# TensorE's order in an attention group: numerators split around the second step's scores

## What was changed

Where a group has both scores and numerators, the first of the two numerator steps moves between the scores of the two steps. A group's order becomes: scores of the first step, numerators of the first step, scores of the second step, denominators (in every second group), numerators of the second step. The signal that the numerators are done stays with the second half. After the last scores, both halves run in one piece as before.

```diff
-            def numerators(g):
-                if g == 0:
+            def numerators(g, steps=(0, 1)):
+                if g == 0 and steps[0] == 0:
                     pe.wait_ge(v_done, BLK // 2)
-                for s in (2 * g, 2 * g + 1):
+                for s in [2 * g + i for i in steps]:
                     kb, pair = place(s)
                     pe.wait_ge(exp_done, s + 1)
                     if s % KPC == 0 and g >= 2:
...
-                ins.then_inc(num_done, 1)
+                if steps[-1] == 1:
+                    ins.then_inc(num_done, 1)
...
             for k in range(ENDG):
                 if k < GROUPS:
                     scores(2 * k)
+                    if BEHIND <= k:
+                        numerators(k - BEHIND, (0,))
                     scores(2 * k + 1)
...
                 if BEHIND <= k < GROUPS + BEHIND:
-                    numerators(k - BEHIND)
+                    numerators(k - BEHIND, (1,) if k < GROUPS else (0, 1))
```

## The program it belongs to

```python
# h = relu(layernorm(x)), x: (8, 2048, 256), 4 heads of 64
scores = einsum('bhnd,bhjcd->bhnjc', q, kc) / sqrt(64)   # 8 chunks of 256 keys
scores = clip(scores, -10.0, 10.0)
scores = where(mask == 0, -10.0, scores)
attn = softmax(scores, axis=-1)                            # within a chunk
ctx = einsum('bhnjc,bhjcd->bhnd', attn, vc)                # sums over all chunks
out = layernorm(ctx @ Wo.T + bo + h) * gamma + beta
x = x + out
# layer 1: x + elu(graph attention of relu(layernorm(x)))
```

## Where the time went without the edit

| | |
|---|---|
| time, median of 3 runs | 572.19 us |
| the profiled execution's own time | 571.57 us |
| its span, slowest core | 569.8 us |
| spans of the 8 cores | 562.1 to 569.8 us |
| TensorE busy over the span | 521.7 us (92%) |
| VectorE, ScalarE, GpSimd busy | 430.2, 378.2, 392.4 us |
| groups with scores and numerators | about 80 to 320 us of the span |

### Its profile

How to read it: one execution, slowest core, us unless ns; L and a number is a source line. 1 busy time by engine, 2 the same in 40 slices (tenths; PEclk the granted TensorE clock), 3 DMA queues, 4 the chain that set the end, 5 groups by cost and what they waited for, 6 DMA issues and landing times.

```text
span 569.8 us, 11334 instructions; the slowest of 8 cores (562.1 to 569.8 us)
## 1 busy us (share of the span) xinstructions
PE 521.7 (92%) x4593; PEld 353.5 (62%) x4593; DVE 430.2 (75%) x643; ACT 378.2 (66%) x439; POOL 392.4 (69%) x255
## 2 busy tenths in 40 slices
PE   7889899999999999999998978839899999999994
PEld 6777634434443444433453326728899999999994
DVE  5985787777788878878868535579989979878744
ACT  3454477767758686676846522469979989889811
POOL 0232465889779996799959972061898989978851
PEclk9879899999999999999999899959899999999998
DMA  7973015454535543444422140150101001000022
GB/s 164 326 175 112 1 40 150 118 138 125 148 82 146 151 114 113 115 135 127 114 52 66 39 113 2 15 98 3 28 12 38 17 23 39 30 11 1 2 75 75
DMA packets 44756, 47.43 MB, mean 83 GB/s; under 512 B 12128, under 2 KB 28320, under 8 KB 44704
## 3 DMA queue, kind: packets, MB, share of 16 engines
q1 hardware_dynamic: 40336, 46.44, 31.0%
q10 hardware_dynamic: 4368, 0.27, 0.6%
HBM read 44.04 MB, written 2.39 MB: 81 GB/s over the span
## 4 chain that ended last, share of the span: by engine, by line
PE 57%; POOL 15%; DVE 9%; DMA 7%; issue 6%; ACT 5%; SPq 1%; DVEq 0%; POOLq 0%; ACTq 0%
PE psA L1551 21%; PE psN L1122 11%; PE psS L1109 11%; POOL e_sums L526 6%; ACT ring_s L1422 4%; PE psDO L1141 3%; PE psS L1055 3%; PE psDO L1163 2%; DMA e_sums<-bv 2%; PE psN L1055 2%; DMA xr<-ei_between 2%; DMA rb_nrm<-reciprocals 2%; POOL red L1339 1%; DVE e_sb L874 1%; POOL ctxT L543 1%
## 5 line engine op out<-in xcount | busy, mean ns | idle before, releaser
L1551 PE MATMUL psA<-xy,ring_p 128*128 128x195 bf16 x1024 | 176.7, 250 | 14.2 <-DVE ring_p L1467 11.5
L1551 PE MATMUL psA<-xy,ring_s 128*128 128x195 bf16 x1024 | 176.7, 250 | 0.0
L1422 ACT ACTIVATE ring_s<-eiB,xr 128x1024 int8<-128x1024 f32 x112 | 118.0, 1134 | 0.0
L1551 PEld LDWEIGHTS psA<-xy,ring_p 128*128 128x128 fp8e4 x1024 | 100.8, 98 | 15.2 <-issue 10.1
L874 DVE SCALAR_TENSOR_TENSOR e_hi<-psS,mask 128x1024 f32<-128x1024 f32 x72 | 87.2, 1217 | 26.3 <-PE psS L1109 24.1
L1551 PEld LDWEIGHTS psA<-xy,ring_s 128*128 128x128 fp8e4 x1024 | 100.6, 98 | 0.3
L758 ACT ACTIVATE e_hi<-e_hi 128x1024 f32<-128x1024 f32 x72 | 74.9, 1054 | 38.0 <-DVE e_hi L874 36.8
L526 POOL TENSOR_TENSOR e_sums<-e_hi 128x1024 f32<-128x1024 f32 x30 | 71.5, 2390 | 19.8 <-ACT e_hi L758 19.8
L526 POOL TENSOR_TENSOR e_sums<-e_sb 128x1024 f32<-128x1024 f32 x24 | 57.4, 2393 | 37.2 <-ACT e_sb L758 37.2
L874 DVE SCALAR_TENSOR_TENSOR e_sb<-psS,mask 128x1024 f32<-128x1024 f32 x56 | 68.0, 1218 | 19.2 <-PE psS L1109 19.1
L758 ACT ACTIVATE e_sb<-e_sb 128x1024 f32<-128x1024 f32 x56 | 58.3, 1054 | 33.2 <-DVE e_sb L874 32.7
(11 more groups left out here) (168 smaller groups left out, 805.1 us busy)
## 6 DMA issues: line engine op xcount, KB each, us to landing
rb_nrm<-reciprocals SPq DMA_DIRECT2D x64, 256.0 KB, 4.1
xr<-adjT SPq DMA_DIRECT2D x24, 512.0 KB, 4.1
eiB<-ei_between SPq DMA_DIRECT2D x7, 512.0 KB, 7.1
wh<-x SPq DMA_DIRECT2D x4, 512.0 KB, 9.5
e_sb<-adjT SPq DMA_DIRECT2D x1, 2048.0 KB, 16.7
rb_nrm<-adjT SPq DMA_DIRECT2D x1, 2048.0 KB, 20.5
xr<-x SPq DMA_DIRECT2D x4, 512.0 KB, 4.4
out<-o_sb SPq DMA_DIRECT2D x4, 512.0 KB, 3.1
```

The source lines that it names most:

```text
L1422: ins = act.activation(ring_s[:, n % RING, k, :], row, ACT.Sign, bias=ejb[:, KC * c + k, hd:hd + 1])
L1551: ins = pe.matmul(psA[:, i % BANKS, br * PARTS * XW:(br + 1) * PARTS * XW], part[:, n % RING, k, tt * TW + j * P:tt * TW + (j + 1) * P], x ...
```

## On the chip

The edit cost 1.2% of the run time.

With the change the kernel takes 578.5 us (median) against 572.3 for the kernel before: ratio 1.0115, 95% interval 1.0065 to 1.0166. It became slower, by 6.2 us and not by the 14 forecast; the time lies inside the range but the size is off by more than half. One execution of the change took 599.9 us, with cores 6 and 7 at a granted clock of 0.93; medians here count such executions, ratios and means over executions leave them out.

The account below looks back on a forecast made before the run. TensorE, busy 229.56 of 236 us, was taken to bound the stretch; 58 added passes at 0.34 us gave 19.7 us, most of the idle 6.4 us hid part, leaving about 14: 572 + 14 = 586 us, range 577 to 594.

Parts of the forecast that it names:

- The cause of the slowdown: TensorE, 80 to 316 us: a second round trip between scores and numerators per group, about 0.34 us each, lengthens the stretch.
- The gross cost: TensorE's queue in the 58 groups with both scores and numerators: 58 x 0.34 = 19.7 us added.
- What hides it: TensorE's idle 6.4 us between 80 and 316 us can hide most of itself against the added passes, leaving about 14 us.
- the shorter waits: TensorE's denominators, waiting 6.2 us in all for GpSimd's sums, come half a block later and find them ready.
- The feared gain: Later half of the loop: evenly spaced scores feed VectorE and GpSimd, waits vanish, 570 us; chance of within 1% 0.12.
- the way to the other side: Strongest rival: GpSimd's 195 us of work was the true pace, half-block passes cost less; 570 us, within 1% given 0.12.

## Afterwards

### Why the prediction was right in its direction and wrong in its size

**The cause of the slowdown: right.** The forecast was that TensorE bounds the attention loop and that each added pass from scores to numerators and back, two switches of tile shape in its queue, would cost 0.34 us. Such passes are what made the kernel slower. Shown: in the loop's undisturbed stretches two groups went from 7.75 to 8.40 us, 0.32 us a group. With the change in every second group alone they took 8.07 us and the kernel 575.8; with a third pass in every second group 8.75 us and 592.9. On the best core the loop without its waits for GpSimd's sums was 253.9, 262.8, 271.7 and 281.5 us with 0, 29, 58 and 87 passes: close to a straight line. The page "TensorEngine Tiling (Array Packing)" of the Trainium skill, Key Properties, says that changing the tiling mode, and not just the tile, drains TensorE. The trace agrees as far as it goes: the seams between products of 64 x 128 and 128 x 32 cost 0.32 us there and back, while denominators and numerators, both 128 x 32, follow each other without one.

**The gross cost: nearly right.** 58 passes at 0.34 us were to add 19.7 us; on the best core, waits for sums taken out, the loop grew by 17.8, 0.31 us a pass.

**What hides it: the step that failed.** Only the recorded idle time of one core, 6.4 us, was subtracted, and the remaining 14 us were taken as the kernel's loss. On the best core that nearly held: the waits for sums fell from 6.6 to 1.2 us and its loop grew by 12.4 us. But the time is that of the slowest of eight cores, and the slower cores had lost more, to stalls that are gone in the slower kernel. Over 11 executions before and three after, the fastest core's span grew by 11.4 us and the slowest core's by 6.2. So of the 7.8 us by which the forecast of 14 was too high, 2.6 are missing on the best core already and 5.2 are what the slowest core got back. One kind of stall was late reciprocals (of the denominators, on their way back through memory): on the core with the longest loop VectorE waited 3.3 us for them, the clip queued behind held TensorE for 2.4 us, and TensorE then ran at half clock, which counts as busy. That pair of groups took 13.97 us against 9.86 on an undisturbed core. The other was half clock after the 2.9 us wait for sums, on four cores, worth 1.4 us of numerators. After the change VectorE's waits for reciprocals in the loop are 0.6 us or less on every core, and seven of eight loops take 272.9 us. So the loop of the core that had the longest grew by only 5.8 us (267.1 to 272.9), the mean loop by 10.1. That the slower pace is what removes the stalls is borne out by the other kernels, one profile each: with 7.75 us for two groups the eight loops spread over 6.6 us, over 16.5 with the denominators moved and over 6.7 with the numerators whole between the scores; with 29, 58 and 87 passes over 1.9, 1.5 and 1.6. No run takes apart how the slower pace does it.

**The rest of the gap.** The core with the longest loop was not the slowest. On the two cores that were, one in each profile, the loop grew by 9.1 us, the scores began 4.4 earlier (57.9 us before, where the other cores began at 51.8 to 54.9; 53.5 after), and the part behind the loop was 2.1 longer: 6.8 in all. So part of the small loss in these profiles is a late start before, which the change does not explain; the cores of the other executions have no trace that would say how often it happens.

**Both ways of hiding counted.** The forecast put the shorter waits down to the later denominators alone. With these moved and no pass added, the waits fell from 6.6 to 3.5 us on most cores; with 29 passes and the denominators in their old place, to 4.0. So place hides about 3.1 us and the pace of half the passes about 2.6.

**The feared gain did not come.** That evenly spaced scores would feed VectorE and GpSimd and leave the time at 570 us was given as the way to the other side. With the scores as far apart, by all numerators and the denominators between them, and no pass added to a group, two groups took 7.74 us, no less than before, and the kernel 580.8 us. Its shortest loop was 8.3 us longer than before; 5.9 of that are longer waits (2.4 for sums, 1.9 for others) and half clock. So spacing gave no gain; and an order without added passes can still lose by its waits.

### What to carry to other kernels

Count in TensorE's queue how often products of different tile shapes follow each other, read the price of one seam from start to start, and let blocks of one shape stay together. When a longer queue is to be hidden by idle time, look at every core and at the granted clock, not at one core's waits: where a stall ends in half clock, the lost time is booked as work, and the slowest core decides. An order that shortens the best core's loop, as the later denominators did by 2.6 us, is worth nothing while another core stalls on a round trip through memory.

### What was not expected of the hardware

Behind a wait of 2.2 to 2.9 us TensorE's granted clock fell to half on some cores (sixteen numerators in 3.2 to 3.5 us instead of 1.86; the 2.2 on core 2 with the change in every second group alone), while on other cores it stayed at 1.00 behind a wait of the same length (2.90 us on core 3 of the kernel before). The slower kernel was also the more even one: seven loops of 272.9 us and one of 274.3, where the kernel before spread over 6.6 us and the one with later denominators over 16.5.
